# A six-stage transformer kernel: alternating the last steps of each stage with the first steps of the next

### What does this kernel compute?

```python
h = layernorm(x) * (1 + ca) + sa
x = x + ga * state_space(h)                  # a causal convolution
h = layernorm(x) * (1 + cb) + sb
for l in range(2):                           # L0_ffn_ref
    q, k, v = split(shift_token(h) @ wqkv[l])        # 8 heads of 64
    q, k = rotary(l2norm(q) * qs[l], l2norm(k) * ks[l])
    h = h + local_attention(q, k, v) @ wo[l]         # windows of 64, look back one
    g = layernorm(shift_token(h)) * lg[l] + lb[l]
    a, b = split(g @ w1[l] + b1[l])                  # 341 + 341
    h = h + (a * gelu(b)) @ w2[l] + b2[l]
x = x + gb * h
h = layernorm(x) * (1 + ca1) + sa1           # "linear" stage, 16 heads of 8
Q, K, V = h @ WQ.T, h @ WK.T, h @ WV.T
x = x + ga1 * einsum('hd,dhe->he', softmax(Q), einsum('dh,he->de', softmax(K.T), V))
h = layernorm(x) * (1 + cb1) + sb1           # "butterfly" stage
x = x + gb1 * (gelu(h @ W_up + b_up) @ W_down + b)   # weights composed on the chip
```

### Which lines change?

The last steps of a stage and the first steps of the next alternate on every engine; `MEET` gives the order (a: a step of the old stage, b: one of the new). The waits for a whole stage become waits in front of single operations (`once(t, 0)`: in front of the first tile), for the buffer or bank that this operation needs. Banks are dealt anew, and the linear and butterfly stages' weight turns move into steps of the first and second FFN. The loop over two layers is written out. The head sums of the linear stage, matmuls against the identity that add up eight products, get `is_transpose=True`. The first FFN no longer does `coupled`.

```diff
-        def pipeline(eng, steps, last, stages, first, rounds, unroll=2):
-            def step(n, parity, inside):
...
-            for n in range(-1, first):
-                step(n, n % unroll, False)
-            hold(eng, s.held)
-            with eng.Fori(0, rounds) as q:
-                for k in range(unroll):
-                    step(q * unroll + (first + k), (first + k) % unroll, True)
-            for n in range(first + unroll * rounds, last):
-                step(n, n % unroll, False)
+        class Pipeline:
...
+        MEET = ("abababab", "ababab", "abababab", "ababab", "abbabab")
+
+        def in_turn(parts):
+            for n in range(-1, parts[0].first):
+                parts[0].step(n)
+            for a, b, order in zip(parts, parts[1:], MEET):
+                a.loop()
+                drain, lead = a.after, -1
+                for which in order:
+                    if which == "a":
+                        a.step(drain)
+                        drain += 1
+                    elif lead < b.first:
+                        b.step(lead)
+                        lead += 1
+                for n in range(lead, b.first):
+                    b.step(n)
+            last = parts[-1]
+            last.loop()
+            for n in range(last.after, last.steps + 4):
+                last.step(n)
...
             def qk(t, par):
+                if once(t, 0):
+                    pe.wait_ge(s.att_weights, N_ATT * (L // TILES + 1))
+                    within(pe, s.g_x, 0, L // TILES * GROUPS)
+                    within(pe, s.g_h, 0, L // TILES * GROUPS)
                 landed(pe, hc, L, t, par)
...
+        BANK_T, BANK_TB, BANK_IN = 0, 1, 6
...
+            def prepare(m, par):
+                if base == 0 and once(m, 2):
+                    pe.wait_ge(s.l1_weights, 16 * 3)
+                    pe.wait_ge(s.oT, TILES)
+                    for j in range(3):
+                        pe.transpose(PS[:, BANK_IN, j * P:(j + 1) * P], wq1[:, j, :], ident[:, :])
...
+                if base == 0 and once(m, GROUPS - 1):
...
+                    for j in range(4):
+                        x = pe.transpose(PS[:, BANK_IN, j * P:(j + 1) * P], wdT[:, j * P:(j + 1) * P], ident[:, :])
+                    x.then_inc(s.wd_ps, 1)
...
             def shifted(m, par):
+                within(pool, s.att_res, base // GROUPS * TILES, m * 4 + 4)
                 within(pool, s.g_tp, base, m - 1)
...
-            with eng.Fori(0, DEPTH) as l:
-                eng.wait_ge(s.att_weights, l * N_ATT + N_ATT)
-                each(eng, l)
-                attention(eng, l * TILES)
-                eng.wait_ge(s.att_res, l * TILES + TILES)
-                eng.wait_ge(s.ffn_weights, l * N_FFN + N_FFN)
-                ffn(eng, l * GROUPS)
-                eng.wait_ge(s.m_res, l * GROUPS + GROUPS)
-                hold(eng, s.held)
...
             def summed(i):
...
                     for d in range(HD1):
-                        x = pe.matmul(PS[:, 4, i * P:(i + 1) * P], QT[:, i, d, :], ident[:, :], start=(d == 0), stop=(d == HD1 - 1))
+                        x = pe.matmul(PS[:, 6, i * P:(i + 1) * P], QT[:, i, d, :], ident[:, :], start=(d == 0), stop=(d == HD1 - 1), is_transpose=True)
...
-                sp.wait_ge(*((s.m_res, GROUPS * l) if l else (s.t2, 8)))
+                sp.wait_ge(*((s.m_res, GROUPS * (l - 1) + 1) if l else (s.t2, 8)))
                 sp.wait_ge(s.buffers, 9)
                 for t in range(4):
                     copy_shifted(sp, l, t)
+                wait(sp, s.m_res, GROUPS * l)
                 sp.dma_start(w1[:, :], a["L0_ffn_w1"][l, :, :]).then_inc(s.ffn_weights, 16)
...
-            attention_layers(pe, pe_attention, pe_ffn)
-            pe_linear(pe)
-            pe_butterfly(pe)
+            after_state_space(pe)
+            in_turn((pe_attention(pe, 0), pe_ffn(pe, 0), pe_attention(pe, TILES), pe_ffn(pe, GROUPS), pe_linear(pe), pe_butterfly(pe)))
```

More of the change, by code:

```diff
@@ L643, in hold @@
             eng.sem_inc(signal, 1)
-        def pipeline(eng, steps, last, stages, first, rounds, unroll=2):
-            def step(n, parity, inside):
-                for lag, f in stages:
-                    if inside or 0 <= n - lag < steps:
-                        f(n - lag, (parity - lag) % unroll)
-            for n in range(-1, first):
-                step(n, n % unroll, False)
-            hold(eng, s.held)
-            with eng.Fori(0, rounds) as q:
-                for k in range(unroll):
-                    step(q * unroll + (first + k), (first + k) % unroll, True)
-            for n in range(first + unroll * rounds, last):
-                step(n, n % unroll, False)
+        NH = len(HT)
@@ new lines, in build, with __init__, step, loop @@
+        class Pipeline:
+            def __init__(self, eng, steps, stages, first, rounds, unroll):
+                self.eng, self.steps, self.stages = eng, steps, stages
+                self.first, self.rounds, self.unroll = first, rounds, unroll
+                self.after = first + unroll * rounds
+            def step(self, n, parity=None):
+                for lag, f in self.stages:
+                    if parity is not None:
+                        f(n - lag, (parity - lag) % self.unroll)
+                    elif 0 <= n - lag < self.steps:
+                        f(n - lag, (n - lag) % self.unroll)
+            def loop(self):
+                hold(self.eng, s.held)
+                with self.eng.Fori(0, self.rounds) as q:
+                    for k in range(self.unroll):
+                        self.step(q * self.unroll + (self.first + k), (self.first + k) % self.unroll)
@@ L661, in tiles, with once @@
+        def once(m, k):
+            return isinstance(m, int) and m == k
         def tiles(eng, stages):
-            pipeline(eng, TILES, TILES + 4, stages, 8, 6, unroll=4)
+            return Pipeline(eng, TILES, stages, 8, 6, 4)
         def landed(eng, slots, L, t, par):
@@ L681, in turn_qk @@
             def turn_qk(t, par):
+                if once(t, 0):
+                    within(pe, s.m_hid, 0, L // TILES * GROUPS * NH)
                 within(pe, s.qk_rot, L, t + 1)
@@ L715, in pv @@
                 landed(pe, ve, L, t, par)
+                if once(t, 0):
+                    within(pe, s.m_res, 0, L // TILES * GROUPS)
                 within(pe, s.v_sb, L, t + 2, TILES)
@@ L873, in pe_turn @@
             for i in range(4):
-                x = pe.transpose(PS[:, 5, i * P:(i + 1) * P], HSG[:, par, i * P:(i + 1) * P], ident[:, :])
+                x = pe.transpose(PS[:, BANK_T, i * P:(i + 1) * P], HSG[:, par, i * P:(i + 1) * P], ident[:, :])
             x.then_inc(s.g_tp, 1)
@@ L880, in pe_turn_back @@
             for i in range(4):
-                x = pe.transpose(PS[:, 6, i * P:(i + 1) * P], HNG[:, i, :], ident[:, :])
+                x = pe.transpose(PS[:, BANK_TB, i * P:(i + 1) * P], HNG[:, i, :], ident[:, :])
             x.then_inc(s.g_tb, 1)
@@ L915, in f @@
                     row, k = HT[j]
+                    x = (NH * par + j) % 2
                     if j == 0:
                         within(pe, s.g_h, base, m + 1)
-                    pr = 2 * ((NH * par + j) % 2)
+                    if once(m, 0) and j < 2:
+                        pe.wait_ge(s.ffn_weights, N_FFN * (base // GROUPS + 1))
+                        pe.wait_ge(*((s.ex, done) if j == 0 else (s.ptT, done)))
                     within(pe, s.m_hid, base * NH, m * NH + j - 1)
-                    pe.matmul(PS[0:k, pr, :], w1[:, row:row + k], HFG[:, par, :], start=True, stop=True)
-                    pe.matmul(PS[0:k, pr + 1, :], w1[:, HID + row:HID + row + k], HFG[:, par, :], start=True, stop=True).then_inc(s.m_gps, 1)
+                    pe.matmul(PS[0:k, UP[x], :], w1[:, row:row + k], HFG[:, par, :], start=True, stop=True)
+                    pe.matmul(PS[0:k, UP[x] + 1, :], w1[:, HID + row:HID + row + k], HFG[:, par, :], start=True, stop=True).then_inc(s.m_gps, 1)
                 return f
             def down(m, par):
+                if once(m, 0):
+                    pe.wait_ge(s.att_res, done)
                 within(pe, s.m_hid, base * NH, m * NH + NH)
@@ L927, in down, with turn @@
                 for j, (row, k) in enumerate(HT):
-                    x = pe.matmul(PS[:, 4, :], w2[0:k, j, :], HD[0:k, j, :], start=(j == 0), stop=(j == NH - 1))
+                    x = pe.matmul(PS[:, 7, :], w2[0:k, j, :], HD[0:k, j, :], start=(j == 0), stop=(j == NH - 1))
                 x.then_inc(s.m_o, 1)
-            pipeline(pe, GROUPS, GROUPS + 2, ((1, up(0)), (2, down), (1, up(1)), (0, lambda m, p: pe_turn_back(pe, base, m, p)), (1, up(2)),
-                                              (-1, lambda m, p: pe_turn(pe, base, m, p))), 3, 2)
+            def turn(m, par):
+                if once(m, 0):
+                    pe.wait_ge(s.qk_n, done)
+                pe_turn(pe, base, m, par)
+            def prepare(m, par):
[4 more added lines that the diff above has]
```

(112 more changed lines are left out.)

96 lines of the change are left out of this document (42 added, 54 removed).

### Where does the old version spend its time?

One profiled execution on the slowest core, in us unless ns is written; L12 is line 12 of the kernel. 1 busy time (PEld: TensorE's weight loads), 2 busy tenths in 40 slices (PEclk: granted clock), 3 DMA queues, 4 the chain that ended last, 5 costly groups with the idle time before them and its releaser, 6 DMA issues.

```text
span 1165.0 us, 23466 instructions
## 1 busy us (share of the span) xinstructions
PE 958.3 (82%) x8069; PEld 659.8 (57%) x8069; DVE 784.3 (67%) x1601; ACT 587.6 (50%) x1337; POOL 624.1 (54%) x363
## 2 busy tenths in 40 slices
PE   2594499999999869876999999998688567776886
PEld 1493157777777644422677777776443357665443
DVE  3979567777777735644777777776366298995442
ACT  2635267777777633213777777776322132120442
POOL 2899476676766612214766667674121168776210
PEclk9996599999999999996999999999899788998899
DMA  8232111211111120001111111111000000000001
GB/s 264 92 109 90 27 37 36 48 34 44 36 35 45 30 58 1 0 3 33 42 39 44 34 46 34 43 37 28 10 1 18 10 19 19 10 0 1 10 27 37
DMA packets 40478, 44.51 MB, mean 38 GB/s; under 512 B 12179, under 2 KB 27486, under 8 KB 40030
## 3 DMA queue, kind: packets, MB, share of 16 engines
q1 hardware_dynamic: 38140, 43.46, 13.7%
q10 hardware_dynamic: 2274, 0.26, 0.2%
HBM read 18.27 MB, written 2.10 MB: 17 GB/s over the span
## 4 chain that ended last, share of the span: by engine, by line
PE 60%; POOL 12%; issue 11%; DVE 10%; ACT 3%; SPq 2%; DMA 1%; DVEq 1%; POOLq 0%; ACTq 0%
PE PS L674 6%; PE PS L721 5%; PE PS L679 5%; PE PS L702 5%; PE PS L675 5%; POOL XB L314 5%; PE PS L1121 5%; PE PS L735 5%; PE PS L710 4%; PE PS L686 4%; PE PS L1264 2%; PE PS L729 2%; PE PS L1270 2%; PE PS L920 2%; PE PS L695 2%
## 5 line engine op out<-in xcount | busy, mean ns | idle before, releaser
L853 POOL TENSOR_TENSOR arena<-arena,ropes 128x1024 f32<-128x1024 f32 x64 | 214.0, 3344 | 210.4 <-DVE arena L825 210.4
L860 POOL TENSOR_TENSOR arena<-arena 128x1024 f32<-128x1024 f32 x64 | 151.2, 2363 | 7.3 <-issue 2.4
L807 DVE TENSOR_REDUCE floor<-arena 128x16 f32<-128x1024 f32 x64 | 78.1, 1220 | 94.3 <-ACT arena L761 94.3
L780 ACT ACTIVATE arena<-PS,mxs 128x128 f32<-128x128 f32 x512 | 139.0, 391 | 0.1
L900 POOL TENSOR_TENSOR rsg<-mvg,mhalf 128x4 f32<-128x4 f32 x32 | 32.3, 1008 | 167.0 <-DVE mvg L896 166.6
L761 ACT ACTIVATE arena<-PS 128x1024 f32<-128x1024 f32 x64 | 65.7, 1027 | 84.6 <-PE PS L675 84.6
L674 PE MATMUL PS<-wqkv,arena 128*128 128x512 f32 x128 | 77.7, 691 | 25.0 <-DVE arena L825 15.1
L832 DVE TENSOR_TENSOR arena<-arena,ropes 128x1024 f32<-128x1024 f32 x64 | 82.5, 1289 | 11.5 <-DVE arena L825 10.9
L843 DVE TENSOR_REDUCE mxs<-PS 128x8 f32<-128x1024 f32 x64 | 78.3, 1224 | 16.5 <-PE PS L702 13.1
L940 ACT ACTIVATE arena<-PS,b1c 128x512 f32<-128x512 f32 (+1 forms) x48 | 33.0, 687 | 110.3 <-PE PS L921 110.3
L735 PEld LDWEIGHTS PS<-arena,wo 128*128 128x128 f32 x512 | 66.9, 191 | 32.7 <-issue 29.0
(11 more groups left out here) (210 smaller groups left out, 2035.7 us busy)
## 6 DMA issues: line engine op xcount, KB each, us to landing
arena<-arena SPq DMA_DIRECT2D x128, 130.0 KB, 2.3
XB<-in_L_ffn_up_weights SPq DMA_DIRECT2D x9, 512.0 KB, 3.6
XB<-in_L_ffn_down_weights SPq DMA_DIRECT2D x9, 512.0 KB, 3.6
arena<-XA SPq DMA_DIRECT2D x128, 32.0 KB, 1.9
arena<-in_L_attn_x SPq DMA_DIRECT2D x2, 1024.0 KB, 6.8
arena<-XB SPq DMA_DIRECT2D x8, 256.0 KB, 2.3
out_x<-arena SPq DMA_DIRECT2D x8, 256.0 KB, 2.3
wqkv<-in_L_ffn_wqkv SPq DMA_DIRECT2D x2, 768.0 KB, 4.5
```

The source lines that it names most:

```text
L780: x = act.activation(EX[:, par % 2, k, :], PS[:, 4 + k // PAIRS, (k % PAIRS) * P:(k % PAIRS + 1) * P], ACT.Exp, bias=mxs[:, k:k + 1])
L853: pool.tensor_tensor(QS, QN[:, par % 2], tab, ALU.mult).then_inc(s.qk_s, 1)
L860: pool.tensor_tensor(QR.rearrange(halves, x=2), QC.rearrange(halves, x=2), QS.rearrange(halves, x=2)[:, :, ::-1, :], ALU.add).then_inc(s.q ...
```

### What were the times without the change?

| What | Value |
|---|---|
| median of 3 runs (lowest, highest) | 1171.59 us (1171.21, 1174.08) |
| the profiled execution: own time, span | 1166.87 us, 1165.0 us |
| mean granted clock of TensorE | 0.935 |
| TensorE busy in the span | 958.3 us (82%) |
| VectorE, ScalarE, GpSimd busy | 784.3, 587.6, 624.1 us |
| TensorE busy around attention to FFN, first, 420-430 and 430-440 us | 6.36, 4.20 us |
| around FFN to attention, 500-510, 510-520, 520-530, 530-540 us | 6.64, 7.87, 4.96, 3.78 us |
| around attention to FFN, second, 820-830 and 830-840 us | 4.56, 7.00 us |
| around FFN to linear, 900-910, 910-920, 920-930, 930-940 us | 9.41, 4.14, 4.39, 2.99 us |
| around linear to butterfly, 1060-1070, 1070-1080, 1080-1090 us | 4.62, 5.92, 7.52 us |

### Did it help?

Faster: a run takes 3.5% less time than it did.

The changed kernel takes 1131.51 us (median of 4, 1130.34 to 1133.37) against 1172.36 us before (median of 4, 1171.21 to 1174.08): ratio 0.9652, 95% interval 0.9631 to 0.9672, 40.9 us less. Its profiled execution has a span of 1130.7 us; TensorE is busy 935.3 us, at a mean granted clock of 0.919.

The account below looks back on a forecast made before the run. The prediction took TensorE to bound the kernel, busy 958.3 of 1165.0 us. Joins 43, clock 5 and head sums 8 sum to 56 us, so 1171.6 - 56 = 1115 us, range 1092 to 1142.

Parts of the forecast that it names:

- TensorE idles at the five joins, and the change gets time back there: At the five joins: TensorE idles about 65 us while one stage drains and the next fills; the change recovers part.
- Two thirds of TensorE's idle time there, 43 us, come back: At the five joins: two thirds of about 65 us idle return, 43 us; drain and fill keep latencies and in-order queues.
- The stops go because the steps alternate: At the joins: alternating a stage's last steps with the next's first removes whole-stage waits, within the 43 us.
- The clock rises at the joins, 5 us: At the joins: of TensorE's busy time at the low clock, some 5 us come back at the higher one.
- Head sums in transpose mode, 8 us, because VectorE leaves no more: Linear stage: sums fall from 2.3 to about 1 us each; VectorE's floor lets 8 us of some 125 go.
- The strongest way to the other side: At the joins: new waits queue ahead of drain work, overlap is lost, table loads added; 1180 us, slower given 0.06.

### Why was the prediction right in direction and too large?

The kernel went from 1172.4 to 1131.5 us, 40.9 us less; the prediction was 1115 us, 56 less. The main cause of the 40.9 us is not the alternation of steps. It is the taking out of the waits for a whole stage, the largest part measured: with those put back, and the old stage's last steps all ahead of the new one's first, the kernel took 1149.8 us against 1136.3 us without them, 13.4 us. SyncE's wait alone, which holds back the copies of the second attention's first tiles, is 4.0 us of that (1140.4 us with it). The head sums in transpose mode are worth 7.2 us (1138.7 us without), the coupling that the first FFN no longer does, whose result nothing read, 4.9 us (1136.4 us with it), and the alternating order 4.8 us (1136.3 us without). The rest was not isolated by a run: 10.6 us by the medians, 14 us if each run is set against the kernel before of its own session. What the change moved out of the joins, weight turns, the bias and the rotary tables, may be it, or the banks dealt anew; but in the profiled executions, of which that of the kernel before was 5 us faster than its median, at most some 3 us are left for it. Its size stays open.

A join is where one stage meets the next; its price is told below by marks, the starts of VectorE's residuals, the operations that write a stage's result for a group or tile. One stretch between marks is sure to some 3 us.

- **TensorE idles at the five joins, and the change gets time back there.** Right. The waits and the order of the steps together are 18.2 us, and some of the moved work belongs there too.
- **Two thirds of TensorE's idle time there, 43 us, come back.** This step failed: the term was mis-sized. By marks the stretches over the five joins gave 2.6, 16.0, 1.1, 6.3 and 3.1 us, 29 us together, and some 7 us of that are the head sums' and the dropped coupling's, by the marks of the runs without each. Idle time is not what a join gives back: the fill of a stage is a chain of latencies that stays, and where its steps are set between those of the drain, the drain becomes longer. From the first attention to its FFN the last residual of attention moved from 429.59 to 444.30 us, and the FFN's first residual only from 450.87 to 449.44 us. With the drain's steps all first these two started at 430.02 and 449.92 us: of the 21.3 us between them in the kernel before, 19.9 us stayed, though no engine waits for the whole stage before its first step any more.
- **The stops go because the steps alternate.** The prediction took the two as one. Without the waits engines overlap by themselves, 13.4 us; the alternating order adds 4.8 us, and does so at one of five joins: with the order kept only from the first FFN to the second attention the kernel lost nothing (1131.3 us).
- **The clock rises at the joins, 5 us.** It did not. The mean granted clock of the profiled executions went from 0.935 to 0.919 (over all executions 0.923 to 0.937 before, 0.919 to 0.926 changed), and slices of 10 us at the joins still show 0.50, 0.66 and 0.71.
- **Head sums in transpose mode, 8 us, because VectorE leaves no more.** The size was right, 7.2 us; the reason holds inside the loop. TensorE's time for the sums fell by 29.8 us, and VectorE, busy 75.00 of 80 us in the loop, let 0.6 us of 17 per group through; the larger part came in the fill and the drain, which the prediction did not look at. Its 2.3 us for one sum were eight times 287 ns, but a sum has sixteen records that overlap: 65.8 us for 32 sums are 2.06 us, so that it came near is luck. Now a sum takes 1.13 us, and a group 3.7 us less, where the prediction had 4 us (its own figures give 5.2).
- **Not counted:** the coupling in the first FFN, 4.9 us, a VectorE operation that the change leaves out. It was in the diff. That it brought the time closer to the forecast is luck: the terms that were counted came to some 36 us, not 56.
- **The strongest way to the other side:** alternation puts the new stage's waits into in-order queues ahead of the drain's work, adds table loads on ScalarE, and the kernel becomes slower. No table load was added (7 before, 7 after). The rest came true in part, at the first join, as told above, and from the linear to the butterfly stage. In the changed kernel's timeline there:

```profile
1012.25 1.07 PE L1195 MATMUL PS<-wqkvT,arena 128*128 128x256 f32 x2 [0.97 <-ACT arena L1221]
...
1015.15 8.42 POOL L1313 TENSOR_TENSOR arena<-arena 128x1024 f32<-128x1024 f32 x4 [2.79 <-issue]
1018.57 0.29 DVE L1269 TENSOR_TENSOR arena<-PS,arena 128x128 f32<-128x128 f32 x1
1023.52 0.61 POOL L1402 COPY arena<-X 128x512 f32<-128x512 f32 x1
1024.62 0.60 PE L921 MATMUL PS<-ident,arena 128*128 128x128 f32 x4
1025.26 0.89 DVE L934 BATCH_NORM_STATS2 stg<-PS 128x6 f32<-128x128 f32 x4 [6.40 <-PE PS L921]
1029.33 1.28 DVE L1245 TENSOR_REDUCE arena<-PS 128x64 f32<-128x512 f32 x2
```

The butterfly's first copy (L1402) stands behind four products of the linear stage in GpSimd's queue. VectorE has the butterfly's statistics (L934) next in its own queue and waits 6.40 us for them, and the maxima of the linear stage's last group (L1245), whose matmuls began at 1012.25 us, start 17.1 us after them. In the kernel before they started 6.9 us after:

```profile
1043.25 0.70 PE L1109 MATMUL PS<-wqkvT,arena 128*128 128x256 f32 x2 [0.97 <-ACT arena L1140]
...
1050.10 1.28 DVE L1164 TENSOR_REDUCE arena<-PS 128x64 f32<-128x512 f32 x2
```

From the sixth to the last linear residual the changed kernel takes 42.4 us, the one with the drain's steps all first 31.2 us; what follows the last residual is shorter in the changed kernel (79.1 against 88.0 us). Together that is 121.4 us, against 119.2, 120.7 and 120.8 us in three runs with the drain first at this join: what the drain loses, the fill gains nearly all back.

### What carries over to other kernels?

Take the waits for a whole stage out first, and the queue's waits that hold back the next stage's loads with them: most of what engines can overlap they then overlap by themselves (here 13.4 us, against 4.8 us for the order set by hand). Alternate steps by hand only where the new stage's first steps do not lean on an engine that the drain still holds, and measure each join for itself. Price a join by what its last chain of latencies loses, not by an engine's idle time in it.

### What was not expected of the hardware?

Before, VectorE's coupling (L969, two tensors read from SBUF) took 2.94 us beside GpSimd's scaling of the rotary tables (L1026), 0.75 us elsewhere; it ended at 504.25 us, 0.56 us after GpSimd's instruction:

```profile
499.18 4.51 POOL L1026 TENSOR_TENSOR ropes<-ropec,qks 128x2048 f32<-128x2048 f32 x1
501.31 2.94 DVE L969 SCALAR_TENSOR_TENSOR XB<-XA,gcol,X 128x512 f32<-128x512 f32 x1
504.96 1.66 PE L920 MATMUL PS<-arena,w 128*85 128x512 f32 x2 [3.36 <-DVE arena L957]
```

TensorE waited 3.36 us for the VectorE operation behind the coupling. So some 2 us (2.94 less 0.75, an estimate) of the part that no run isolated may lie here.

The changed kernel scales the tables at 450.52 us for 4.54 us, beside VectorE operations that read PSUM and one tensor in SBUF, and those took their usual 0.74 and 0.75 us:

```profile
450.52 4.54 POOL L1127 TENSOR_TENSOR ropes<-ropec,qks 128x2048 f32<-128x2048 f32 x1 [1.56 <-DMA qks<-in_L_ffn_k_scale]
451.88 0.75 DVE L1052 SCALAR_TENSOR_TENSOR arena<-PS,b1c,arena 128x512 f32<-128x512 f32 x1 [1.03 <-ACT arena L1019]
```

The Trainium skill, SBUF — State Buffer, section "SBUF: two separate sides", says that VectorE and GpSimd share a pair of ports that one holds for a whole instruction, and that an operation of VectorE with two SBUF inputs needs it against a GpSimd operation that reads SBUF; the trace agrees, with 2.94 us where 0.75 us is usual.

The granted clock in the linear stage's loop, from the second to the sixth residual, fell from 0.92 (52.37 us of TensorE's work in 68 us) to 0.79 (42.49 in 66 us). With the sums as plain matmuls again it was 0.83, with 55.82 us in 68 us, and in the other runs 0.79 to 0.82. So neither the sums' mode nor the order of the steps is what lowered it. Each kernel has one profiled execution; what lowered the clock was not found.
